# Filler products on TensorE ahead of five normalisations, two routings and a dispatch

## The diff under test

A helper multiplies the identity by a matrix of ones into a PSUM bank that nobody reads at that time, a given number of times, with no wait of its own. It is called at seven places of TensorE's stream: in `gat` (which runs twice) ahead of normalisations 2 and 4, ahead of normalisations 3, 5 and 7, twice ahead of a wait for the routing, and once ahead of the last dispatch's wait. In all 142 products are added.

```diff
@@ -674,6 +674,11 @@
                                                    xn[:, h, k * P:(k + 1) * P], ident[:, :])
                 last.then_inc(sem("ln_tp"), 1)
 
+            def keep_clock(steps, bank):
+
+                for _ in range(steps):
+                    mm(ps[:, bank, 0:P], ident[:, :], ones[:, :], start=True, stop=True)
+
             def normalised(n):
                 pe.wait_ge(sem("ln_Ta"), turned(n))
                 pe.wait_ge(sem("ln_Tv"), turned(n))
@@ -863,6 +868,7 @@
                 nc.tensor.transpose(ps[:, 3, 0:P], bd[:, 0, :], ident[:, :]).then_inc(sem("bd_turn"), 1)
                 pe.wait_ge(sem("bdT_ready"), n + 1)
                 mm(ps[:, 3, P:P + 4 * KD], bdT, alr, start=True, stop=True).then_inc(sem("alr_done"), 1)
+                keep_clock(20, 0)
                 layernorm_T(lnidx)
                 normalised(lnidx)
                 pe.wait_ge(sem("alr_ready"), n + 1)
@@ -931,6 +937,7 @@
             gat(0, 2)
 
 
+            keep_clock(24, 0)
             layernorm_T(3)
             normalised(3)
             for h in range(NH):
@@ -1128,12 +1135,14 @@
                 last.then_inc(sem("positions"), 1)
 
 
+            keep_clock(24, 0)
             layernorm_T(5)
             normalised(5)
             product_T(U_R2, 0, xT, True, True)
             pe.wait_ge(sem("r2_ready"), 1)
             pe.wait_ge(sem("late_in"), 32 + 256 + 256)
             scores(hT, S("wr2"), rw1[:, D:D + E2])
+            keep_clock(12, 0)
             pe.wait_ge(sem("route_ready"), 1)
             for h in range(NH):
                 last = nc.tensor.transpose(ps[0:E2, 2, h * P:(h + 1) * P], rt[:, 5, h, :], ident[:, :])
@@ -1371,11 +1380,14 @@
             used(U_L3G, last)
 
 
+            keep_clock(24, 3)
             layernorm_T(7)
             normalised(7)
             scores(xT, S("rw"), None)
+            keep_clock(12, 0)
             pe.wait_ge(sem("route_ready"), 2)
             positions()
+            keep_clock(6, 0)
 
             pe.wait_ge(sem("onehot3_ready"), 1)
             for k in range(KD):
```

## What the kernel has to compute

```python
x = x + _L0_gnn_ref(_layernorm(x), ...)      # relational graph convolution with a gate
x = x + _L0_ffn_ref(_layernorm(x)[None], ...)[0]
x = x + _L1_gnn_ref(_layernorm(x), ...)      # graph attention, 12 heads
x = x + _L1_ffn_ref(_layernorm(x)[None], ...)[0]   # 16 experts and a shared one
x = x + _L2_gnn_ref(_layernorm(x), ...)      # graph attention, 12 heads
x = x + _L2_ffn_ref(_layernorm(x)[None], ...)[0]   # router of two layers, top 2 of 8 experts
x = x + _L3_gnn_ref(_layernorm(x), ...)      # graph convolution
x = x + _L3_ffn_ref(_layernorm(x)[None], ...)[0]   # top 1 of 8 experts

# routing of the last one
logits = x @ router_w
probs = softmax(logits)
p, e_idx = max(probs), argmax(probs)
```

## Where the time went without the edit

| | before |
|---|---|
| median of 3 runs | 2518.59 us (2512.04 to 2523.43) |
| profiled execution | 2518.53 us, span 2516.9 us |
| TensorE products busy | 1987.6 us, 79% of the span |
| TensorE weight loads busy | 1060.9 us, 42% |
| VectorE, ScalarE, GpSimd busy | 536.2, 522.3, 261.4 us |
| mean granted TensorE clock | 0.886 |
| chain that ended last | TensorE 51%, DMA 30%, ScalarE 10%, VectorE 6% |

### Its profile

The page is one execution under the profiler, slowest core; times in us unless marked ns, Lnnn a source line. Parts: engine busy times, 40 slices in busy tenths (PEclk is TensorE's granted clock), DMA queues, the critical chain, the costliest instruction groups (busy, mean ns, idle before and its releaser), DMA issues.

```text
span 2516.9 us, 33329 instructions
## 1 busy us (share of the span) xinstructions
PE 1987.6 (79%) x14566; PEld 1060.9 (42%) x14568; DVE 536.2 (21%) x905; ACT 522.3 (21%) x978; POOL 261.4 (10%) x373
## 2 busy tenths in 40 slices
PE   9999999999768665656777776656557799999777
PEld 5753377334564222223334432222226555554343
DVE  6027710575264000000000000000015300001111
ACT  0159810885240000000000000000014111111110
POOL 1227700573000000000000000000000000000000
PEclk9999999999779878788889897787777899999979
DMA  5530023000503999999999999999960599899932
GB/s 195 138 113 1 1 95 111 21 1 1 225 1 121 429 429 429 429 429 430 428 428 428 428 428 428 428 428 428 430 268 1 224 381 410 331 405 390 394 135 89
DMA packets 80334, 686.51 MB, mean 273 GB/s; under 512 B 42953, under 2 KB 42953, under 8 KB 43346
## 3 DMA queue, kind: packets, MB, share of 16 engines
q1 hardware_dynamic: 80210, 684.67, 65.6%
HBM read 683.86 MB, written 0.79 MB: 272 GB/s over the span
## 4 chain that ended last, share of the span: by engine, by line
PE 51%; DMA 30%; ACT 10%; DVE 6%; issue 2%; SPq 1%; POOL 0%; DVEq 0%; ACTq 0%; POOLq 0%
DMA ring<-in_weights 28%; PE ps L647 8%; ACT ps L1541 5%; PE ps L1020 4%; PE ps L1236 3%; PE ps L1254 3%; PE ps L1031 3%; PE ps L1219 3%; PE ps L1208 3%; DMA late<-in_weights 3%; PE ps L786 3%; PE ps L960 2%; ACT late L1516 2%; PE ps L800 1%; PE ps L766 1%
## 5 line engine op out<-in xcount | busy, mean ns | idle before, releaser
L1020 PE MATMUL ps<-ring,scratch 128*32 128x256 f32 x3096 | 252.8, 475 | 170.9 <-DMA ring<-in_weights 170.9
L1883 DVE TENSOR_TENSOR scratch<-ps,qTs 128x1024 f32<-128x1024 f32 x192 | 231.2, 1223 | 204.2 <-ACT ps L1541 202.2
L1020 PEld LDWEIGHTS ps<-ring,scratch 128*32 128x32 f32 x3096 | 109.4, 132 | 313.4 <-DMA ring<-in_weights 217.7
L2013 DVE TENSOR_TENSOR scratch<-scratch,ps 128x128 f32<-128x128 f32 x96 | 27.7, 288 | 915.6 <-ACT scratch L1641 915.6
L1541 ACT ACTIVATE ps<-ps,bgr 128x1024 f32<-128x1024 f32 x192 | 204.9, 1084 | 30.3 <-PE ps L786 28.8
L786 PE MATMUL ps<-late 64*128 64x512 f32 x768 | 199.4, 624 | 10.8 <-DVE scratch L1883 9.7
L1641 ACT ACTIVATE scratch<-ps 128x128 f32<-128x128 f32 x96 | 26.6, 278 | 766.0 <-PE ps L1020 766.0
L1031 PE MATMUL ps<-ring,scratch 128*32 128x384 f32 x1032 | 163.4, 646 | 23.5 <-ACT scratch L1643 23.5
L1020 PE MATMUL ps<-late,scratch 128*32 128x256 f32 x1512 | 111.9, 440 | 67.8 <-DMA late<-in_weights 67.8
L562 POOL TENSOR_TENSOR scratch<-scratch 128x512 f32<-128x512 f32 x96 | 121.8, 1269 | 300.7 <-DVE scratch L1883 294.4
L542 POOL TENSOR_TENSOR late<-late,mask 32x256 f32<-32x256 f32 x192 | 113.7, 608 | 61.2 <-ACT late L1488 53.1
(11 more groups left out here) (337 smaller groups left out, 2448.3 us busy)
## 6 DMA issues: line engine op xcount, KB each, us to landing
ring<-in_weights SPq DMA_DIRECT2D x197, 2304.0 KB, 21.2
late<-in_weights SPq DMA_DIRECT2D x91, 2304.0 KB, 21.6
qTs<-in_qT SPq DMA_DIRECT2D x32, 96.0 KB, 3.0
x<-in_x SPq DMA_DIRECT2D x1, 768.0 KB, 4.6
out<-x SPq DMA_DIRECT2D x1, 768.0 KB, 3.6
sm<-in_small SPq DMA_DIRECT2D x1, 347.0 KB, 5.1
bgr<-in_small SPq DMA_DIRECT2D x16, 0.8 KB
scratch<-in_edges SPq DMA_DIRECT2D x1, 51.0 KB, 1.9
```

The lines of the kernel that those rows point to most:

```text
L1020: last = mm(ps[32 * j:32 * j + 32, 0, 0:2 * P], xe[par][:, 3 * part + kk, :], unit(u)[:, b:b + 2 * P], start=part == 0 and kk == 0, stop=p ...
L1883: tt(prod(c)[:, bs, :, :], ps[:, b:b + 2, :].rearrange("p a (i n) -> p a i n", n=NB), q_re[:, c % 4, c // 4, :].rearrange("p (b i) -> p b ...
```

## Expected

TensorE's low clock after normalisation and routing waits was taken as the limit. 3 x 1 + 2 x 0.75 + 0.5 = 5 us, less about 1 us for luck lost, gave 2514.5 us, range 2506 to 2521.

## Timing with the edit

The edit hardly moved the run time (-0.47%).

The kernel with the fillers took 2508.32 us (median of 4 runs, 2504.73 to 2508.62) against 2518.84 us before: ratio 0.9953, 95% interval 0.9935 to 0.9972. A second measurement of the same kernel (12 runs) gave 0.9960, 0.9944 to 0.9975. So it is 0.4 to 0.5% faster, some 10 us, and both intervals lie clear of 1. The profiled execution has a span of 2505.6 us against 2516.9 us, 11.3 us less, at a mean clock of 0.901 against 0.886.

A forecast was written before the change was run, and what follows sets the result against it.

The forecast's parts named there:

- The clock as the limit: Behind normalisation and routing waits TensorE resumes at low clock: 0.22 us per 128-column instruction against about 0.12 at full clock.
- How long the fillers last: At the waits, 20 to 24 fillers last 2.4 to 2.9 us warm, 4.4 to 5.2 us cold; 2.2 to 6.5 us stay idle.
- The small products behind stay cold: Behind attention and normalisation 7 transposes, small products follow idle 1.1 us and 2-to-16-column products at clock 0.50; given little.
- They delay nothing: Fillers fit inside the gaps of 4.57, 9.45 and 5.45 us, so they hold nothing up.
- Nothing won at normalisations 3 and 5: Ahead of normalisations 3 and 5, gaps of 9.45 us each, the clock has fallen again by the end: no gain.
- Nearly every microsecond won here shortens the whole: Where the change acts, weight transfers start when a routing or slot is done, so they move along with the gain.
- The end: Normalisation 7's transposes win about 1 us, products behind its routing 0.5 to 1 us, the 6 fillers perhaps 0.5 us.
- luck lost: `product_T` behind normalisation 5 ran at 1.00 already and may now start cold: about 1 us taken off the sum.

## Looking back

### Why the prediction had the direction and undersized the gain

The forecast was 2514.5 us, 4 us faster, within 2506 to 2521 us and most likely no change beyond 0.5%; measured were 2508.3 us and, again, 2505.9 us. The gain of some 10 us (0.4 to 0.5%) is more than double the forecast 4 us.

**The main cause.** TensorE used to come out of the waits for normalisations and routings with its clock at 1.2 GHz, granted 0.50, and an instruction of 128 columns or fewer then took 0.22 us instead of 0.12 us. The fillers keep it at 2.4 GHz across the waits that they fill. At the first attention's entry the clock was 1.00 through fillers and transposes, the transposes took 1.53 instead of 2.82 us and the 24 two-column instructions 2.84 instead of 5.28 us. From the transposes of normalisation 7 to the end of the last dispatch passed 23.8 to 25.4 us in the five traces with the last three calls, and 30.0 to 30.6 us in the five without. That it is the clock, and not that TensorE is kept at work, was shown at the attentions with 16 fillers of 2 columns in place of 20 of 128: ahead of the second attention's transposes TensorE was then busy without a break, yet the clock fell from 1.00 to 0.50 in the midst of the fillers, the transposes took 2.82 us, and the time from the attention's 24-column product to the softmax's first row (its entry) was 17.06 us, as before, where 20 full fillers brought it to 14.3 us.

**The clock as the limit: right.** The prediction read from the rows that products behind the waits ran at half pace, and that this is what can be given back. The Trainium skill, "TensorE: Matmul & The Clock Gate", Part 1, says the same, that throttling is the default and activity lifts it; the trace agrees, with 1.00 behind the wait that was filled and 0.50 behind 4.0 us of idle time.

**How long the fillers last: wrong, and this is the step that failed.** The prediction took 20 to 24 fillers for 2.4 to 2.9 us warm, by the pace of 0.12 us in a row that read "x24". That row counts instructions, and a plain float32 product is two of them (that loop issues 12 products): 20 fillers are 40 instructions and 4.71 us. They fill the attention's wait of 4.57 us, where 2.2 us were thought to stay idle. Halving them put the prediction's picture on the chip: with 10 fillers 2.25 us stayed idle, the transposes took 1.95 and 2.20 us at the two attentions, the two-column instructions 5.28 us, and the entry, 17.05 us before, fell by 0.6 to 0.9 us, against 2.4 to 3.9 us with 20.

**"The small products behind stay cold": wrong, and it follows from the first.** The prediction gave them little, since the clock had stayed at 0.50 through them. Entering warm, they keep the high clock for part or all of their time: 2.84, 4.03 and 3.56 us at the three places (both attentions and the last scores) where they had taken 5.28 to 5.29 us.

**"They delay nothing": wrong at a routing.** At the mis-sized length 12 fillers fit a 3.94 us wait. In the two traces of the whole change the ones at the last routing ran mostly cold, took 5.47 us, and the position products started about 1.2 us late; in the three other traces with these fillers they took 4.2 to 4.5 us and the delay was 0.3 us at most. It was outweighed: they and the six behind them lift the clock for the dispatch, 10.57 instead of 12.49 us. The prediction had 0.5 to 1 us for the one and 0.5 us for the other.

**"Nothing won at normalisations 3 and 5": right for their transposes in the whole change, not borne out by the time.** After their 24 fillers 4.0 us stay idle and the transposes take 2.8 us, as forecast. But these fillers, with the 12 of the first routing, took the kernel from 0.9997 to 0.9966 of the time before when they were added to the attentions' alone. Where they win is not shown. One candidate is the 36-product `product_T` behind normalisation 5, 72 instructions: 15.8 us in three of four traces with these fillers, 17.5 to 18.5 us in five of six without. The prediction feared the reverse, because the one trace of before that it had showed this product warm, a good draw.

**"Nearly every microsecond won here shortens the whole": not borne out at the attentions.** Both attentions together, up to the transposes behind each, took 120.0 to 125.4 us in the five traces with 20 fillers and 131.4 to 138.0 us in the five without. Yet the kernel with these fillers alone measured 0.9997 (0.9976 to 1.0017). Part of what the traces win there is given back right behind: the expert stage from normalisation 3 to the second attention took 1134.8 to 1136.4 us in those five and 1127.7 to 1135.7 us in the others. Why is open, and each of these traces is one execution.

**The sum.** The end (normalisation 7, routing, dispatch) was put at 2 to 2.5 us. It is 4.6 to 6.8 us in the traces, and with its fillers alone the kernel gained 0.21% (0.05 to 0.36%), some 5 us: this term was mis-sized, and that is well supported. The kernel without the end's fillers gained 0.34% (0.21 to 0.47%), of which the prediction had about 2 us for the attentions, 0.75 us for the first routing and minus 1 us for luck lost. How it divides is not settled. The attentions' fillers gained nothing alone, and added to the middle and the end they took the ratio from 0.9979 to 0.9960; the middle's gained with the attentions' and not with the end's alone (0.9979 with and without). It looks as if these two groups gain together, but the intervals of each pair overlap (barely so where the middle joins the attentions), and no run had the middle's alone.

**The range.** It held the first measurement and missed the second by 0.1 us. The kernel before, timed beside the second, was itself at 2516.0 us, and its ratio of 0.9960 applied to 2518.8 us gives 2508.8 us, inside. That the time fell within the range is owed to the range's width: the 4 us in its middle came from a filler half as long as it is, and from small products that were thought to stay cold.

### What to carry to other kernels

Before sizing filler work, check what one call becomes: compare the number of calls in a loop with the count in the row, and take the length per call. Then size it to the wait as it is at the high clock, up to its end, and look at the idle time that is left: behind fillers of 128 columns, 0 to 1.1 us kept the clock here, 2.25 us half lost it and 4.0 us mostly or wholly lost it; and check that at the low clock it doesn't outlast the wait. Fillers of 2 columns did not keep it even where nothing stayed idle. Judge such a change by a dozen runs, and by the stage where all traces agree; two traces differ by several microseconds in stages that no edit touched.

### What the runs showed of the hardware

- The clock fell while TensorE was busy: in the midst of 32 two-column instructions that ran for 4.80 us with no idle time behind them, it went from 1.00 to 0.50, and again to 0.50 by the end of the same 32 in 3.83 us at the other attention. Through and behind 40 instructions of 128 columns in 4.71 us it was 1.00.
- One program's time spreads over 20 us: the kernel before went from 2507.7 to 2527.8 us in its single runs, at a mean granted clock of 0.879 to 0.896, and the slower runs mostly had the lower clock. The Trainium skill, "TensorE: Matmul & The Clock Gate", Part 1, explains that the monitor runs freely and does not start anew with a kernel, so that the same program meets it elsewhere each time; the spread agrees, though no run here shows the monitor itself.
- The same gap can cost nothing or over 5 us. With the attentions' fillers alone, a wait of 1.42 us inside the first attention's loop was followed by a clock of 0.50 (8 instructions in 1.97 us) and 25.3 us to the transposes of normalisation 3; the same wait in the second attention of that execution by a clock of 1.00 (1.11 us) and 19.7 us to those of normalisation 5.
